# Layer norm's 1/sqrt(variance + epsilon) moved from ScalarE and VectorE to GpSimd's power

## The diff under test

The variance plus epsilon is now added up by GpSimd into `std`, which then raises it to the power -0.5 into `rstd`; VectorE waits for that and normalises. ScalarE's five square roots and VectorE's five reciprocals are gone. The first small activation of ScalarE's program is an exponential in place of a square root, and the one after the last norm is gone. A small memset of GpSimd (`ft`) that came last in its program now stands between the fourth norm and the fifth.

```diff
+        half = sb("half", [128, 1])
...
+            nc.gpsimd.memset(half[:], -0.5)
             nc.gpsimd.memset(eps[:], EPS).then_inc(consts, 1)
...
-            pool.wait_ge(lo_ready, JOBS)
-            nc.gpsimd.memset(ft[:, :, DH1:DH1 + 1], 1.0).then_inc(ft_ones, 1)
+            for n in range(2 + L):
+                pool.wait_ge(stats_ready, n + 1)
+                nc.gpsimd.tensor_tensor(std[:], mv[:, 1:2], eps[:], ALU.add).then_inc(var_ready, 1)
+                pool.wait_ge(var_ready, n + 1)
+                nc.gpsimd.tensor_tensor(rstd[:], std[:], half[:], ALU.pow).then_inc(rstd_ready, 1)
+                if n == L:
+                    pool.wait_ge(lo_ready, JOBS)
+                    nc.gpsimd.memset(ft[:, :, DH1:DH1 + 1], 1.0).then_inc(ft_ones, 1)
...
-            def std_of(n):
-                act.wait_ge(stats_ready, n + 1)
-                nc.scalar.activation(std[:], mv[:, 1:2], ACT.Sqrt, bias=eps[:]).then_inc(std_ready, 1)
...
-            nc.scalar.activation(spare[:], eps[:], ACT.Sqrt)
+            nc.scalar.activation(spare[:], eps[:], ACT.Exp)
             act.wait_ge(onehot_f, 4)
-            std_of(0)
             nc.scalar.copy(oh_dstb[:], oh_dst[:]).then_inc(onehot_b, 1)
...
                 for j in range(5, 11):
                     high(j0 + j)
-                std_of(1 + l)
                 high(j0 + 11)
                 turned_relus(1 + l, l)
...
-            std_of(1 + L)
-            nc.scalar.activation(spare[:], eps[:], ACT.Exp)
             act.wait_ge(xhatT_psum, pieces_before(2 + L))
...
             def normalise(n, halves):
-                dve.wait_ge(std_ready, n + 1)
-                link(V.reciprocal(rstd[:], std[:]))
+                dve.wait_ge(rstd_ready, n + 1)
                 for a, b, _ in PIECES[n]:
```

More of the change, by code:

```diff
@@ L213, in build @@
         ef_psum, count_psum, vlr_psum = sem("ef_psum"), sem("count_psum"), sem("vlr_psum")
-        mix_ready = sem("mix_ready")
+        mix_ready, var_ready = sem("mix_ready"), sem("var_ready")
         ef_ready, count_ready, vlr_ready = sem("ef_ready"), sem("count_ready"), sem("vlr_ready")
@@ L217, in build @@
         edge_psum, edge_ready = sem("edge_psum"), sem("edge_ready")
-        stats_ready, std_ready, xhat_ready = sem("stats_ready"), sem("std_ready"), sem("xhat_ready")
+        stats_ready, rstd_ready, xhat_ready = sem("stats_ready"), sem("rstd_ready"), sem("xhat_ready")
         xhatT_psum, hT_ready = sem("xhatT_psum"), sem("hT_ready")
```

## The program it belongs to

```python
def _layernorm(x, g, b):
    mu = jnp.mean(x, axis=-1, keepdims=True)
    var = jnp.var(x, axis=-1, keepdims=True)
    return (x - mu) * jax.lax.rsqrt(var + EPS) * g + b
...
for l in range(L):                                   # L = 3
    msgs = nodes[src] + nodes[dst] + edge_proj
    agg = jax.ops.segment_sum(msgs, dst, num_segments=n)
    h = jnp.concatenate([nodes, agg], axis=-1) @ W1[l].T + b1[l]
    h = jax.nn.relu(_layernorm(h, ln_g[l], ln_b[l]))
    nodes = h @ W2[l].T + b2[l] + nodes
qkv = nodes @ Wqkv.T + bqkv
...
scores = jnp.einsum('nhd,mhd->hnm', q, k)
probs = jax.nn.softmax(scores, axis=-1)
attended = jnp.einsum('hnm,mhd->nhd', probs, v).reshape(n, D) @ Wo.T + bo
...
h = jnp.maximum(_layernorm(x), 0.0)                  # the last norm
e = jax.nn.leaky_relu(a1[src] + a2[dst])             # graph attention
w = jnp.exp(e - m[dst])
```

## The kernel as it stood

| what | before |
|---|---|
| median of 3 runs (lowest to highest) | 158.64 us (158.54 to 158.73) |
| profiled execution | 158.67 us |
| its span in the profile | 156.9 us |
| TensorE busy | 146.3 us (93%) |
| VectorE busy | 137.2 us (87%) |
| ScalarE busy | 108.2 us (69%) |
| GpSimd busy | 2.0 us (1%), 14 instructions |
| mean granted TensorE clock | 0.994 |
| chain that ended last, by engine | TensorE 70%, VectorE 22%, ScalarE 4% |

### Profiler output for the unedited kernel

The page is one execution under the profiler, slowest core; times in us unless marked ns, Lnnn a source line. Parts: engine busy times, 40 slices in busy tenths (PEclk is TensorE's granted clock), DMA queues, the critical chain, the costliest instruction groups (busy, mean ns, idle before and its releaser), DMA issues.

```text
span 156.9 us, 2694 instructions
## 1 busy us (share of the span) xinstructions
PE 146.3 (93%) x1005; PEld 136.9 (87%) x1005; DVE 137.2 (87%) x243; ACT 108.2 (69%) x180; POOL 2.0 (1%) x14
## 2 busy tenths in 40 slices
PE   6989999999979999979999989999999989989980
PEld 6888899998869999959999959999999979969860
DVE  6987897999889999888999978999778989886794
ACT  3069614987595898678598669498596998248930
POOL 4000000000000000000000000000000000000000
PEclk9999999999999999999999999999999999999997
DMA  4999899999999999987878990048930000000002
GB/s 132 385 423 363 296 425 418 432 425 416 428 427 421 411 423 418 371 321 247 280 259 289 343 390 7 2 94 201 238 73 0 2 4 0 0 0 4 0 31 69
DMA packets 5826, 37.13 MB, mean 237 GB/s; under 512 B 1044, under 2 KB 1622, under 8 KB 2390
## 3 DMA queue, kind: packets, MB, share of 16 engines
q1 hardware_dynamic: 5593, 36.77, 62.4%
q10 hardware_dynamic: 221, 0.20, 0.4%
HBM read 36.52 MB, written 0.39 MB: 235 GB/s over the span
## 4 chain that ended last, share of the span: by engine, by line
PE 70%; DVE 22%; ACT 4%; issue 2%; DVEq 0%; ACTq 0%
PE bank L361 16%; PE bank L358 16%; PE bank L367 15%; DVE xhat L943 4%; PE bank L483 3%; DVE w_lo L988 2%; DVE stats L933 2%; DVE shared L921 2%; PE bank L644 2%; PE bank L388 2%; PE bank L588 2%; PE bank L584 2%; PE bank L592 2%; PE bank L394 2%; DVE shared L952 2%
## 5 line engine op out<-in xcount | busy, mean ns | idle before, releaser
L988 DVE TENSOR_TENSOR w_lo<-ring,w_hi 128x1152 fp32r<-128x1152 f32 x52 | 68.8, 1352 | 2.3 <-ACT w_hi L754 2.2
L754 ACT CAST w_hi<-ring 128x1152 fp32r<-128x1152 f32 x52 | 58.7, 1158 | 8.5 <-PE bank L367 4.3
L358 PE MATMUL bank<-w_hi,aggT_hi 128*128 128x384 f32 x84 | 19.9, 344 | 0.0
L361 PE MATMUL bank<-w_lo,aggT_hi 128*128 128x384 f32 x84 | 19.4, 338 | 0.0
L367 PE MATMUL bank<-w_hi,aggT_lo 128*128 128x384 f32 x84 | 19.0, 341 | 0.0
L358 PE MATMUL bank<-w_hi,nodesT_hi 128*128 128x384 f32 x72 | 18.0, 357 | 0.0
L361 PE MATMUL bank<-w_lo,nodesT_hi 128*128 128x384 f32 x72 | 16.5, 336 | 0.0
L367 PE MATMUL bank<-w_hi,nodesT_lo 128*128 128x384 f32 x72 | 16.4, 335 | 0.0
L361 PEld LDWEIGHTS bank<-w_lo,aggT_hi 128*128 128x128 f32 x84 | 14.9, 188 | 0.4 <-DVE w_lo L988 0.4
L358 PEld LDWEIGHTS bank<-w_hi,aggT_hi 128*128 128x128 f32 x84 | 14.7, 188 | 0.6 <-ACT aggT_hi L720 0.5
L367 PEld LDWEIGHTS bank<-w_hi,aggT_lo 128*128 128x128 f32 x84 | 14.7, 188 | 0.1
(11 more groups left out here) (145 smaller groups left out, 222.0 us busy)
## 6 DMA issues: line engine op xcount, KB each, us to landing
ring<-wstream SPq DMA_DIRECT2D x26, 1152.0 KB, 9.9
ring<-wo SPq DMA_DIRECT2D x1, 2304.0 KB, 13.2
shared<-ef SPq DMA_DIRECT2D x4, 512.0 KB, 6.2
we_sb<-we SPq DMA_DIRECT2D x1, 768.0 KB, 5.1
x_sb<-x SPq DMA_DIRECT2D x1, 384.0 KB, 4.9
out<-ring SPq DMA_DIRECT2D x3, 128.0 KB, 1.7
small<-small_in ACTq DMA_DIRECT2D x1, 161.0 KB, 4.3
brow<-bias_p SPq DMA_DIRECT2D x6, 6.0 KB
```

What stands on the lines that cost most here:

```text
L358: pe.matmul(bank[:, 0:HF], his[i], w_hi[:, js, i, :], start=start and i == 0, stop=False)
L361: pe.matmul(bank[:, 0:HF], his[i], w_lo[:, js, i, :], start=False, stop=False)
L754: nc.scalar.copy(w_hi[:, j % JSLOTS, :, :], ring[:, g % SLOTS, part * JU:(part + 1) * JU, :]).then_inc(hi_ready, 1)
L988: V.tensor_tensor(w_lo[:, j % JSLOTS, :, :], ring[:, g % SLOTS, part * JU:(part + 1) * JU, :], w_hi[:, j % JSLOTS, :, :].bitcast(F32), ALU ...
```

## A guess before measuring

The kernel was taken as bound, where the change acts, by a serial chain through five layer norms. 158.64 plus 0.85 for the norms minus 0.23 for the table load gave about 159.2 us, range 157.9 to 162.3.

## Measured

Run time went up by 1.0%.

| | before | after |
|---|---|---|
| median | 158.69 us (4 runs, 158.54 to 159.08) | 160.37 us (4 runs, 160.36 to 160.43) |
| profiled execution | 158.67 us | 160.36 us |
| its span | 156.9 us | 158.6 us |
| GpSimd busy | 2.0 us, 14 instructions | 5.7 us, 25 instructions |
| ScalarE busy | 108.2 us | 103.2 us |

The ratio of the times is 1.0101, with a 95% interval of 1.0079 to 1.0122: slower by 1.7 us. I had forecast slower, 159.2 us, with a range of 157.9 to 162.3.

What follows compares the result with a forecast made beforehand.

Steps and rivals of the forecast that it cites:

- the power: GpSimd's power in each norm: estimated at 0.35 us without a profile row, more than the add.
- The chain: At each of five norms, aggregate, square root, reciprocal and normalising were said to run serially with no slack before TensorE.
- the add: GpSimd's two-input add on one column in each norm: estimated at 0.2 us.
- three hand-overs: Into GpSimd, from its add to its power, and out again: about 0.05 us each per norm.
- the piece: GpSimd's add, power and hand-overs per norm: 0.7 us, 0.17 more than before; 0.85 us over five norms.
- The replaced piece: Time removed per norm, from the square root's start to the normalising's start: 0.53 us.
- a power as cheap as the add: Strongest case for the other side: power 0.2 us, each norm 0.55, about as before; with the table load's share, 158.3 us.
- The table load's gain: Ahead of the first attention exponential: removing the load gives 0.23 us, since the exponential's input is ready only at 115.33.
- ScalarE's earlier weight cast: ScalarE's next weight cast no longer waits for the statistics, but gives nothing because TensorE waits for the normalised values.

## Afterwards

### Why the prediction was right in direction and low in size

**The main cause.** The kernel is 1.7 us slower because the power on GpSimd takes 0.55 us on a 128x1 operand, with each of the five norms on the critical path. With a multiplication of two constants in the power's place, everything else as in the changed kernel, the time was 158.72 us, level with the 158.65 of the kernel before on the same chip. That puts the whole loss, 1.65 us, on the power's duration beyond a cheap instruction: 0.36 us five times is 1.8 by the traces.

**The chain was read rightly.** The prediction said that the norm's aggregate, its square root, its reciprocal and the normalising stand without slack on the chain, five times. In the trace after, every norm adds its 0.33 to 0.37 us, and with the power taken twice in a row each of the five pieces grew by another 0.62 to 0.64 us.

**The step that was mis-sized: the power.** It was put at 0.35 us for want of a row, more than an add because no plain arithmetic gives it. It measured 0.55. The other terms held: the add was put at 0.20 and measured 0.19; three hand-overs were put at 0.05 each and measured 0.07, 0.07 and 0.03. So the piece was put at 0.70 us, and measured 0.92; against the old one the five norms were to cost 0.85 us and cost 1.8. The direction hung on this guess: it came out because a power is dearer than an add, which no row showed beforehand. Without the add the piece still took 0.66 us, and the kernel 159.07, slower than before by 0.26%: the power by itself is dearer than the square root (0.29 us) and reciprocal (0.16 us) with their hand-overs.

**A smaller slip.** The replaced piece was counted from the start of the square root, 0.53 us. Counted from the end of the aggregate, as the new piece was, it is 0.55. The sum 158.64 + 0.85 - 0.23 comes to 159.26 us. For a power as cheap as the add the prediction gave 158.3, where its own terms give 158.5; the kernel with the multiplication, which is that case, measured 158.72, because the table load gave nothing.

**The table load's gain was forecast and did not last.** The prediction followed the chain of waits through a 1.28 us table load on ScalarE and credited 0.23 us, the time by which VectorE's maxima were ready earlier. The load did leave, and at 119 us the kernel had made up 0.20 us; at 124 us it had lost it again. At the exponential TensorE was busy without a gap, and a later weight cast on ScalarE stands behind a copy that waits for a TensorE product, not for the exponentials. That copy began at 121.11 before and at 122.48 after, 1.37 late, as late as the fourth norm was, and VectorE's next work waited for the cast. The same swing shows in the changed kernel with the table load put back: 0.21 us more at the load and none of it left at the end (it took 160.73 us; the 0.39 us that its trace is late arise 40 us ahead of the load). The step that failed was to read the chain as the only path: it names one of two that ran level within about 0.1 us.

By the Trainium skill, ScalarE: Activation LUTs, section What ACT_TABLE_LOAD costs, every switch costs about 1.28 us of load and another 1.38 of drain. This case's trace agrees on the load (1.283 us) and shows no such drain: the load began 0.02 us after the cast ahead of it ended, and the exponential ran 0.01 us after the load.

**What else was argued.** That ScalarE's earlier weight cast would give nothing fits the trace, in which each norm's delay is that of its chain; it wasn't tried by itself. The small give-back of 0.1 us after the first norm sits where TensorE's two bias products took 0.43 us before and 0.33 after. That the delay took up a wait for the transfer of the bias rows isn't shown, and one trace speaks against it: with the multiplication in the power's place they took 0.33 as well, starting at 19.09 us against 19.10 before.

### What to carry to other kernels

Moving a tiny operation to an idle engine pays only by what its own duration and hand-overs are beside those it replaces: here an engine that was busy 1% of the time made the kernel slower, because 0.55 us of power stood where 0.29 and 0.16 us had been. Time a single call of the new operation, at its real shape, before placing it five times on a serial chain. And before crediting the removal of something on the chain, look for what another engine holds at the same moment: its gain lasts only until that engine's work is waited for.

### What the runs showed of the hardware that was not expected

- GpSimd's power on a 128x1 operand takes 548 to 553 ns, an add or a multiplication of that shape 189 to 195. It costs the same after a rest of tens of microseconds as right behind another instruction. A hand-over into GpSimd, or from one of its instructions to its next through a semaphore, takes 0.07 us on the chain, and between VectorE and ScalarE 0.02.
- A longer wait on one tiny operation can also cost TensorE's clock. In the changed kernel TensorE is idle for 0.97 us ahead of the second norm's transposes, and the granted clock stays at 1.00 through that norm. With the power taken twice it is idle for 1.60 us, and behind the second, third and fourth norm a stretch at 0.50 follows. In that execution (168.19 us against 160.36) 3.1 us of the loss are added chain and 4.7 lie in those stretches; the median of its four runs was 167.05. The Trainium skill, TensorE: Matmul & The Clock Gate, section What's actually happening, names two states of the clock, half rate and full rate. The windows inside the slow stretches agree, at 0.50, and those around them, at 1.00.
- Four versions of the changed kernel that differ in nothing that lasts on the path measured 160.37 us (as changed), 160.71 (with an unused one-column tensor), 160.73 (with ScalarE's table loads put back) and 160.90 (with both), each within about 0.4 us over its own runs. Differences of 0.3 us between two builds are not evidence of a cause here.
